# Attention layers on one core: probabilities become the weights, the output is evicted and transposed, the mask comes from two halves, and every queue gets a new order

## The chip, the cores and the metric

One NeuronCore of a Trainium2 chip runs the whole program in one launch. The metric is the device time of one execution in microseconds (us). Five queues run side by side and meet only at semaphores: TensorE (PE in the profile, with its weight loads as PEld), VectorE (DVE), ScalarE (ACT), GpSimd (POOL) and SyncE (SP), which starts most transfers.

## What is computed

The reference is a model of a few blocks: a cross-attention and a mixture of experts, a gated linear-attention block with position embeddings, and last six layers of windowed attention with a feed-forward each. The change lies in these six layers (x is 8 batches of 128 tokens of width 128):

```python
for i in range(DEPTH):          # 6
    x = attn_layer(shift_tokens(x), Wqkv[i], q_scale[i], k_scale[i], Wo[i]) + x
    x = ffn_layer(shift_tokens(x), ln_g[i], ln_b[i], W1[i], b1[i], W2[i], b2[i]) + x
```

`attn_layer` projects to 16 heads of 64, normalises and rotates q and k, and lets each window of 32 queries see its own 32 keys and the 32 before it, under a mask (a key after the query or more than 32 before it gets a huge negative score). Softmax, times the values, times `Wo`. `ffn_layer` is a layer norm, a gated GELU product of width 341, and `W2`.

## The kernel before, in words

The six layers are 48 **units**, one per layer and batch. Four batches are a **half**, for which the feed-forward runs once, so there are 12 halves. The loop `for u in range(-3, UNITS + 7)` stands at the end of each engine's program (POOL line 525, ACT 756, DVE 1193, PE 1669). Each engine walks the same u, with its own list of steps for several units at once: unit u + 2 is projected while u + 1 is transposed, u is scored and u - 1 is finished. The order of the steps is written out by hand for each engine; j = u % 4 says which of them belong to the half's feed-forward. Engines run their lists strictly in order, and each step waits for the semaphores that it names.

The steps of a unit n on TensorE, with the lines of the functions:

- `project` (1526): q and k, four products of 128x128 by 128x512 into banks 0 to 3; `project_v` (1537): the values, two such products into the two banks of the other pair (`pair(n)` is banks 4, 5 or 6, 7, by the parity of n).
- ACT `squares` (689), DVE `square_sums` (1077), `floor` (1083), ACT `norms` (713), DVE `norms` (1088): the norms of q and k. DVE `rotary` (1060) multiplies by the tables, POOL `rotate` (494) adds the two parts, POOL `scale_keys` (500) scales the keys. ACT's `norms` waits for DVE's `floor`.
- `transposed` (1549): q and k back into banks 0 to 3, four transposes a bank, evicted by `qkt_out`, on ACT for banks 0 to 2 (697) and on DVE for bank 3 (1144). `project` of the next unit waits for that eviction, bank by bank.
- `scores` (1561): two bf16 products of the identity with the mask (`band16`, 128x512) fill the unit's pair of banks; 64 products of 64 rows by 32 weight columns add the scores. Before it, `scores(n)` waits until the values of unit n + 1, which lie in the same banks, are evicted (`v_ready`, by `v_out`, DVE 1127 for the first half and ACT 683 for the second).
- DVE `maxima` (1109) and `negated` (1114), ACT `exps` (722, two heads at a time, 16 in all), DVE `sums_out` (1121, reciprocals), POOL `scale_probs` (488), `probs_transposed` (1591, four transposes for each of two banks), evicted by `pt_out` (DVE 1134, ACT 703).
- `attend` (1600): the values are the weights (64x64), the transposed probabilities stream, 64 and 32 columns at a time, so the output comes out transposed. Both halves e of the key rows write the same bank, in different partitions:

```python
value = d_vs[buf][rows_, 1, cols]
...
m = mm(bank[pair(n) + r][rows_, i * S + q0:i * S + q1], value, d_pt[rows_, r, i, q0:q1])
```

- `ot_out` (ACT 708, DVE 1139) evicts it, `out_projected` (1625) multiplies by `Wo` (eight products of 128 columns), DVE `residual` (1150) adds.
- The half's feed-forward: POOL `ffn_shift` (509), `mean` (1635), DVE `centred` (1156), ACT `normed_square` (735), `variance` (1642), ACT `normed_guess` (739: logarithm and exponential), DVE `newton` (1160) and `ffn_normed` (1164), `gates` (1646) and `values` (1655), ACT `gelu` (747) between two table loads, DVE `ffn_gate` (1173), `ffn_w2` (1661), DVE `ffn_out` (1183).
- `stage_x` (472) on POOL copies the shifted input of a unit to its place. SP's `stack_values` (387) starts four transfers per unit that lay the values out for the windows which cross halves; SP also loads the layers' weights.

Every float32 product is issued as two passes, so the profile counts two matmuls for one. Products go through the helpers of lines 1240 (`mm`) and 1243 (`transpose`), which is why the profile shows these two lines.

## Time and profile before

| | us |
|---|---|
| runs shown | 1297.43, 1299.67, 1303.65 |
| median of them | 1299.67 |
| the profiled execution | 1295.25 |
| its span, first to last instruction | 1293.4 |

The profile is of one execution, and all rows come from it. Its own time is 4.4 us under the median of the runs shown. Times in rows are from the start of the span. A timeline's line merges neighbouring instructions of one kind: start, time from the first start to the last end, engine, line, operation, output <- input, how many; idle time ahead of it and who ended it stand in brackets. The modelled end of a matmul lies some 0.1 to 0.2 us after the next one's start, so durations of TensorE are best taken from start to start.

### The profile page before, as it was taken

The page shows a single profiled execution, that of the slowest core. Times are in us where ns is not written, and L with a number is a line of the kernel's source. Part 1 is how long each engine was busy: PE and PEld are TensorE (multiplying, and loading weights), DVE is VectorE, ACT ScalarE, POOL GpSimd, SP SyncE. Part 2 cuts the span into 40 slices and gives each one's busy share as a digit, 9 for nine tenths or more (in the row PEclk, how much of TensorE's full clock was granted, in tenths as well). Part 3 has the DMA queues.
Part 4 walks back from the last instruction along what each step waited for, and adds up shares of the span by engine and source line. Part 5 has one row for each costly group of instructions (what it writes and reads, how often), then busy time and mean ns, then how long its engine had stood idle before and what let it go on. Part 6 is the DMA issues. An engine that isn't in the chain of part 4 may idle for free.

```text
span 1293.4 us, 38819 instructions
## 1 busy us (share of the span) xinstructions
PE 1198.2 (93%) x15530; PEld 825.1 (64%) x15530; DVE 975.3 (75%) x1864; ACT 789.1 (61%) x2649; POOL 657.0 (51%) x743
## 2 busy tenths in 40 slices
PE   5997999969976899999999999999999999999975
PEld 2875677646752577676767676766667676667662
DVE  5664433444677899898989898989989898989832
ACT  4763111123323678787877777787878777778751
POOL 5777650050003566565656465656656565646520
PEclk8888899979987899999999999999999999999986
DMA  4211221102330111131103111131113110111100
GB/s 153 61 55 52 63 62 33 48 1 98 130 131 16 34 36 34 35 100 51 35 19 103 48 35 34 35 97 38 35 35 100 42 44 18 52 51 35 35 3 16
DMA packets 41122, 67.97 MB, mean 53 GB/s; under 512 B 6758, under 2 KB 21100, under 8 KB 40188
## 3 DMA queue, kind: packets, MB, share of 16 engines
q1 hardware_dynamic: 36828, 57.19, 15.0%
q0 software_dynamic: 4128, 8.46, 2.3%
q8 instruction: 117, 1.92, 0.6%
q14 instruction: 49, 0.40, 0.1%
HBM read 31.55 MB, written 0.52 MB: 25 GB/s over the span
## 4 chain that ended last, share of the span: by engine, by line
PE 80%; DVE 12%; issue 3%; ACT 3%; POOL 1%; DMA 0%; DVEq 0%; SPq 0%; POOLq 0%; ACTq 0%
PE bank L1240 70%; PE bank L1243 11%; DVE ar L1070 1%; DVE ar L1073 1%; ACT ar L548 1%; DVE d_n L1096 1%; DVE ln_t L802 1%; DVE ln_t L800 1%; DVE d_ss L1080 1%; ACT ar L695 1%; DVE mx L1112 1%; DVE ar L835 1%; DVE xn L810 0%; DMA row<-rows 0%; POOL ar L498 0%
## 5 line engine op out<-in xcount | busy, mean ns | idle before, releaser
L1240 PE MATMUL bank<-ar 64*32 64x64 f32 (+7 forms) x12856 | 578.4, 237 | 18.4 <-DVE ar L1170 5.0
L1240 PEld LDWEIGHTS bank<-ar 64*32 64x32 f32 (+3 forms) x12856 | 474.7, 131 | 179.1 <-issue 164.1
L548 ACT ACTIVATE ar<-bank 128x512 f32<-128x512 f32 (+1 forms) x354 | 204.5, 609 | 183.0 <-PE bank L1243 152.3
L729 ACT ACTIVATE ar<-bank,nb,d_rq 128x64 f32<-128x64 f32 x768 | 308.7, 445 | 4.6 <-DVE nb L1118 4.0
L498 POOL TENSOR_TENSOR ar<-ar 128x512 f32<-128x512 f32 x192 | 244.0, 1274 | 130.8 <-DVE ar L1073 127.5
L1240 PE MATMUL bank<-ar,d_xs 128*128 128x512 f32 x576 | 288.6, 616 | 9.0 <-issue 4.2
L1243 PE MATMUL bank<-con,ar 128*128 128x128 f32 x1448 | 201.9, 284 | 23.5 <-DVE ar L1049 8.8
L1243 PEld LDWEIGHTS bank<-con,ar 128*128 128x128 f32 x1448 | 169.4, 145 | 66.5 <-issue 34.1
L729 ACT ACTIVATION_READ_ACCUMULATOR ar<-bank,nb,d_rq 128x1 f32 x768 | 189.6, 247 | 0.0
L1240 PEld LDWEIGHTS bank<-ar,d_xs 128*128 128x128 f32 x576 | 99.0, 193 | 91.7 <-issue 66.6
L1080 DVE TENSOR_REDUCE d_ss<-ar 128x8 f32<-128x512 f32 x192 | 130.5, 680 | 23.1 <-ACT ar L695 22.5
L436 POOL DMA_INDIRECT ar<-rpe,idx x128 | 122.1, 954 | 42.6 <-issue 42.6
L695 ACT ACTIVATE ar<-bank 128x512 f32<-128x512 f32 x192 | 115.8, 603 | 45.5 <-PE bank L1240 42.5
L492 POOL TENSOR_TENSOR ar<-ar,rsum 128x512 f32<-128x512 f32 x96 | 100.0, 1042 | 65.8 <-DVE rsum L1125 62.9
L1073 DVE TENSOR_TENSOR ar<-bank,d_tab 128x512 f32<-128x512 f32 x192 | 130.6, 680 | 0.0
L1070 DVE TENSOR_TENSOR ar<-bank,d_tab 128x512 f32<-128x512 f32 x192 | 129.0, 672 | 0.7 <-ACT ar L695 0.7
L507 POOL TENSOR_TENSOR ar<-ar,d_rn 128x512 f32<-128x512 f32 x96 | 102.3, 1086 | 17.0 <-DVE d_rn L1098 17.0
L483 POOL COPY d_xs<-xn 64x128 f32<-64x128 f32 x48 | 14.0, 293 | 171.9 <-DVE xn L810 122.8
L625 ACT ACTIVATE ar<-bank,b_b 128x512 f32<-128x512 f32 x32 | 22.0, 687 | 88.8 <-PE bank L1240 88.8
L1240 PE MATMUL bank<-xn,ar 128*128 128x512 f32 (+2 forms) x144 | 64.1, 591 | 6.9 <-DVE xn L810 6.5
L1112 DVE TENSOR_REDUCE mx<-bank 128x8 f32<-128x512 f32 x96 | 61.3, 679 | 1.1 <-PE bank L1240 1.1
L1096 DVE TENSOR_TENSOR d_n<-d_n,d_ss 128x32 f32<-128x32 f32 x48 | 60.5, 1260 | 1.7
(172 smaller groups left out, 1111.2 us busy)
## 6 DMA issues: line engine op xcount, KB each, us to landing
ar<-ar SPq DMA_DIRECT2D x192, 128.0 KB
ar<-w_qkv SPq DMA_DIRECT2D x6, 1536.0 KB, 7.3
ar<-ar SPq DMA_DIRECT2D x16, 512.0 KB, 2.9
ar<-e_w SPq DMA_DIRECT2D x16, 256.0 KB, 3.1
ar<-w_o SPq DMA_DIRECT2D x6, 512.0 KB, 4.1
ar<-rpe,idx POOLq DMA_INDIRECT x128, 2.5
ar<-w SPq DMA_DIRECT2D x6, 341.0 KB
ar<-w SPq DMA_DIRECT2D x6, 128.0 KB
```

The costliest lines, as they stand in the source:

```text
L436: pool.indirect_dma_start(c_pe[:, v, :], None, rpe, bass.IndirectOffsetOnAxis(ap=idx[:, v:v + 1], axis=0)) \
L492: pool.tensor_tensor(d_p[:, r], d_p[:, r], by, ALU.mult).then_inc(sem("p_scaled"), 1)
L498: pool.tensor_tensor(d_qk[:, c, :], d_t1[:, c, :], d_t2[:, c, :], ALU.add).then_inc(sem("rot_sum"), 1)
L507: pool.tensor_tensor(k, k, r, ALU.mult).then_inc(sem("keys"), 1)
L548: return act.activation(dst, src, ACT.Copy)
L695: act.activation(d_sq[:, c, :], f32v(c), ACT.Square).then_inc(sem("sq"), 1)
L729: e = act.activation(d_p[:, r, p, :], bank[pair(n) + r][:, p * KW:(p + 1) * KW], ACT.Exp, bias=nb8[:, r, p:p + 1], scale=d_rq[n % 2][:, 2 ...
L1070: dve.tensor_tensor(d_t1[:, c, :].rearrange("p (h d) -> p h d", d=DD), f32v(c).rearrange("p (h d) -> p h d", d=DD), d_tab[:, layer, c // 2 ...
L1073: dve.tensor_tensor(d_t2[:, c, :].rearrange("p (h z d) -> p h z d", z=2, d=DD // 2), src[:, :, ::-1, :], d_tab[:, layer, c // 2, 1].rearra ...
L1080: dve.reduce_sum(d_ss[:, 8 * c:8 * c + 8], d_sq[:, c, :].rearrange("p (h d) -> p h d", d=DD), AX.X) \
L1240: return pe.matmul(dst, lhs_t, rhs, start=start, stop=stop, **kw)
L1243: return pe.transpose(dst, src, ident[0:src.shape[0], 0:src.shape[0]])
```

## The change

In `attend` the transposed probabilities become the weights (64 rows by the 32 queries of one window) and the values stream (64 columns); each half e of the key rows writes its own bank, and the output has queries on partitions. It is evicted (`o_out`, one bank on DVE, one on ACT), transposed (`output_transposed`, eight transposes), and evicted again by `ot_out`, now both on DVE. The two mask products become products of 64 rows each: `query16` picks the mask row for each query, and each half of the rows holds a copy of the two kinds of rows. `qkt_out` 3 and `v_out` 0 go from DVE to ACT. Every engine's list is in a new order, banks of the feed-forward change, `project` 2 and 3 come before `project_v`, `scores` of the next unit and `probs_transposed` end TensorE's list, and `ffn_w2` moves from j = 2 to j = 1. POOL's `ffn_shift` runs one unit later than before. `w_o` is laid out for the new order of the output's columns. The diff, cut:

```diff
-MEAN_BANK, VAR_BANK, OUT_BANK = 0, 1, 7
-GATE_BANKS, VALUE_BANKS = (2, 7, 6), (1, 5, 0)
+MEAN_BANK, VAR_BANK, OUT_BANK = 2, 3, 2
+GATE_BANKS, VALUE_BANKS = (1, 4, 5), (6, 0, 2)
...
-    band = np.where(own == 0, np.concatenate([same, np.full((P, WINDOW), -MASKED)], 1), np.concatenate([before, same], 1))
+    band = np.where(first, np.concatenate([same, np.full((P, WINDOW), -MASKED)], 1), np.concatenate([before, same], 1))
+    q, k = i[None, :], i[:, None] % (P // 2)
+    query = np.where(q < WINDOW, k == q, k == WINDOW + q % WINDOW)
...
+        d_o, _ = carve(ar2, half2 + 4 * 4 * S + 2 * 4 * S, 2, N)
...
                 j = u % G
+                ffn_shift(u - 2, ("rot_sum", u + 1, 2), ("rot_sum", u + 1, 1), ("rot_sum", u + 1, 0), ("keys", u, 3))
+                if j == 3:
+                    stage_x(u + 2)
+                if j == 0:
+                    stage_x(u + 2)
+                scale_probs(u - 1, 0)
                 scale_probs(u - 1, 1)
-                if j == 1:
-                    stage_x(u + 2, ("p_scaled", u - 1, 1), ("rot_sum", u + 1, 0), ("p_scaled", u - 1, 0))
-                rotate(u + 1, 1)
                 if j == 2:
-                    stage_x(u + 2, ("rot_sum", u + 1, 1), ("p_scaled", u - 1, 1), ("rot_sum", u + 1, 0), ("p_scaled", u - 1, 0))
-                if j == 0:
-                    stage_x(u + 2, ("rot_sum", u + 1, 1), ("p_scaled", u - 1, 1), ("rot_sum", u + 1, 0), ("p_scaled", u - 1, 0))
-                rotate(u + 1, 2)
+                    stage_x(u + 2, ("p_scaled", u - 1, 1), ("p_scaled", u - 1, 0))
                 rotate(u + 1, 3)
                 scale_keys(u + 1, 2)
+                if j == 0:
+                    stage_x(u + 3, ("keys", u + 1, 2), ("rot_sum", u + 1, 3), ("p_scaled", u - 1, 1), ("p_scaled", u - 1, 0))
                 scale_keys(u + 1, 3)
-                ffn_shift(u - 1, ("keys", u + 1, 3), ("keys", u + 1, 2), ("rot_sum", u + 1, 3), ("rot_sum", u + 1, 2))
-                if j == 2:
-                    stage_x(u + 3)
-                scale_probs(u, 0)
                 rotate(u + 2, 0)
+                rotate(u + 2, 1)
+                rotate(u + 2, 2)
 
         @block.scalar
         def _(act):
...
             act.wait_ge(sem("consts_loaded"), 48)
-            for dst, src in ((ident16, ident), (band16, band), (causal16, causal)):
+            for dst, src in ((ident16, ident), (band16, band), (query16, query), (causal16, causal)):
                 copy(dst[:, :], src).then_inc(sem("masks16"), 1)
...
 
+            def o_out(n, e):
+                if unit(n):
+                    act.wait_ge(sem("o_ps"), n + 1)
+                    copy(d_o[:, e, :], f32v(pair(n) + e)).then_inc(sem(f"o_out{e}"), 1)
+
             def ot_out(n, r):
                 if unit(n):
-                    act.wait_ge(sem("ot_ps"), 2 * n + r + 1)
+                    act.wait_ge(sem("ot_ps"), nth("ot_ps", n, r))
                     copy(flat(d_ot[:, r]), f32v(pair(n) + r)).then_inc(sem("ot"), 1)
 
             def norms(n):
...
                 hl, j = u // G, u % G
+                v_out(u + 1, 1)
+                exps(u - 1, 1, 6, 8)
+                norms(u + 1)
+                if j == 1:
+                    normed_square(hl - 1)
+                    normed_guess(hl - 1)
+                qkt_out(u + 1, 0)
                 qkt_out(u + 1, 1)
                 pt_out(u - 1, 1)
-                norms(u + 1)
+                squares(u + 2, 0)
                 exps(u, 0, 0, 2)
-                if j == 1:
-                    normed_guess(hl - 1)
-                squares(u + 2, 0)
+                squares(u + 2, 1)
                 exps(u, 0, 2, 4)
+                o_out(u - 1, 1)
+                qkt_out(u + 1, 2)
+                exps(u, 0, 4, 6)
+                if j == 1:
+                    table(hl - 1, GELU_TABLES)
+                    gelu(hl - 1, 2)
+                qkt_out(u + 1, 3)
                 exps(u, 1, 0, 2)
-                ot_out(u - 1, 0)
-                exps(u, 0, 4, 6)
-                squares(u + 2, 1)
+                if j == 1:
+                    gelu(hl - 1, 0)
+                    gelu(hl - 1, 1)
+                squares(u + 2, 2)
+                if j == 1:
+                    table(hl - 1, TABLES)
                 exps(u, 0, 6, 8)
+                squares(u + 2, 3)
                 exps(u, 1, 2, 4)
                 exps(u, 1, 4, 6)
-                qkt_out(u + 1, 2)
-                exps(u, 1, 6, 8)
-                if j == 1:
-                    table(hl - 1, GELU_TABLES)
-                v_out(u + 2, 1)
-                if j == 1:
-                    gelu(hl - 1, 1)
-                    gelu(hl - 1, 0)
-                squares(u + 2, 2)
-                if j == 0:
-                    normed_square(hl - 1)
-                if j == 1:
-                    gelu(hl - 1, 2)
-                    table(hl - 1, TABLES)
-                squares(u + 2, 3)
-                qkt_out(u + 2, 0)
+                v_out(u + 2, 0)
 
         @block.vector
...
                 hl, j = u // G, u % G
-                v_out(u + 1, 0)
-                if j == 2:
-                    ffn_gate(hl - 1, 1)
-                sums_out(u - 1, 1)
-                if j == 2:
-                    ffn_gate(hl - 1, 2)
-                if j == 1:
-                    centred(hl - 1)
                 square_sums(u + 1, 2)
-                if j == 2:
-                    ffn_gate(hl - 1, 0)
-                rotary(u + 1, 2)
                 square_sums(u + 1, 3)
-                pt_out(u - 1, 0)
+                sums_out(u - 1, 0)
+                rotary(u + 1, 3)
                 if j == 2:
                     ffn_out(hl - 1)
+                sums_out(u - 1, 1)
                 floor(u + 1)
+                if j == 1:
+                    centred(hl - 1)
                 maxima(u, 0)
+                norms(u + 1)
+                negated(u, 0)
+                pt_out(u - 1, 0)
+                if j == 1:
+                    newton(hl - 1)
                 maxima(u, 1)
-                negated(u, 0)
+                if j == 1:
+                    ffn_normed(hl - 1)
+                rotary(u + 2, 0)
                 negated(u, 1)
-                rotary(u + 1, 3)
-                norms(u + 1)
-                if j == 1:
-                    newton(hl - 1)
+                o_out(u - 1, 0)
+                rotary(u + 2, 1)
+                if j == 1:
+                    ffn_gate(hl - 1, 2)
+                ot_out(u - 1, 0)
                 ot_out(u - 1, 1)
-                rotary(u + 2, 0)
                 square_sums(u + 2, 1)
+                rotary(u + 2, 2)
+                query_norms(u + 1)
+                if j == 1:
+                    ffn_gate(hl - 1, 1)
                 residual(u - 1)
                 if j == 1:
-                    ffn_normed(hl - 1)
-                sums_out(u, 0)
-                rotary(u + 2, 1)
-                qkt_out(u + 1, 3)
-                query_norms(u + 1)
+                    ffn_gate(hl - 1, 0)
                 square_sums(u + 2, 0)
 
...
                 for r in range(2):
-                    mm(f32v(pair(n) + r), ident16[:, :], band16[:, :].unsqueeze(1).broadcast_to([P, DH // 2, KW]),
+                    rows_ = slice(DD * r, DD * (r + 1))
+                    mm(f32v(pair(n) + r), query16[rows_, :], band16[rows_, :].unsqueeze(1).broadcast_to([DD, DH // 2, KW]),
                        start=True, stop=False)
                 for t in range(2):
                     for i in range(4):
...
                         cols = slice((4 * r + i) * DD, (4 * r + i + 1) * DD)
-                        for q0, q1 in ((0, 64), (64, 96), (96, 128)):
+                        for w in range(S // WINDOW):
+                            q = slice(w * WINDOW, (w + 1) * WINDOW)
                             for e in range(2):
                                 rows_ = slice(e * h, (e + 1) * h)
-                                if q0 == 64:
+                                if w == 2:
                                     value = d_vs[buf][rows_, 1, cols]
-                                elif (q0 == 0) == (e == 0):
+                                elif (w < 2) == (e == 0):
                                     value = v[rows_, e, cols]
                                 else:
                                     value = d_vs[buf][rows_, 0, cols]
-                                m = mm(bank[pair(n) + r][rows_, i * S + q0:i * S + q1], value, d_pt[rows_, r, i, q0:q1])
-                    m.then_inc(sem("ot_ps"), 1)
+                                m = mm(bank[pair(n) + e][q, cols], d_pt[rows_, r, i, q], value)
+                m.then_inc(sem("o_ps"), 1)
+
+            def output_transposed(n, e):
+
+                if not unit(n):
+                    return
+                pe.wait_ge(sem(f"o_out{e}"), n + 1)
+                for i in range(4):
+                    m = transpose(bank[pair(n) + e][:, i * S:(i + 1) * S], d_o[:, e, i * S:(i + 1) * S])
+                m.then_inc(sem("ot_ps"), 1)
 
             def out_projected(n):
 
...
                 hl, j = u // G, u % G
-                if j == 2:
-                    freed_half("gated", hl - 1, 1)
-                scores(u)
-                if j == 2:
-                    ffn_w2(hl - 1)
-                if j == 1:
-                    freed_norm("ln_centred", hl - 1)
                 transposed(u + 1, 0)
                 transposed(u + 1, 1)
-                if j == 2:
-                    freed_half("y_updated", hl - 1)
                 probs_transposed(u - 1, 1)
                 project(u + 2, 0)
-                if j == 1:
-                    freed(qkt_sem(1), u + 1, 1)
-                    variance(hl - 1)
+                project(u + 2, 1)
                 attend(u - 1)
-                if j == 1:
-                    freed_norm("ln_step", hl - 1, 3, 2)
-                project(u + 2, 1)
+                transposed(u + 1, 2)
+                if j == 1:
+                    freed("o_out1", u - 1)
+                    gates(hl - 1, 2)
+                transposed(u + 1, 3)
+                if j == 1:
+                    freed("rotated", u + 2, 0)
+                    values(hl - 1, 1)
+                output_transposed(u - 1, 0)
+                if j == 1:
+                    freed(qkt_sem(2), u + 1, 2)
+                    values(hl - 1, 2)
+                if j == 1:
+                    freed_half("gelu", hl - 1, 2)
+                output_transposed(u - 1, 1)
+                if j == 1:
+                    freed("rotated", u + 2, 1)
+                    gates(hl - 1, 0)
+                if j == 1:
+                    freed_half("gated", hl - 1, 2)
+                project(u + 2, 2)
+                if j == 1:
+                    freed_both("ot", u - 1)
+                    gates(hl - 1, 1)
+                project(u + 2, 3)
+                if j == 1:
+                    freed_half("gelu", hl - 1, 1)
                 out_projected(u - 1)
-                transposed(u + 1, 2)
-                transposed(u + 1, 3)
                 project_v(u + 2, 0)
+                if j == 1:
+                    freed("p", u, 0)
+                    values(hl - 1, 0)
                 project_v(u + 2, 1)
                 if j == 0:
                     mean(hl - 1)
                 if j == 1:
-                    freed(qkt_sem(2), u + 1, 2)
-                    gates(hl - 1, 0)
-                    freed("p", u, 1)
-                    gates(hl - 1, 1)
-                    values(hl - 1, 2)
-                    gates(hl - 1, 2)
-                if j == 1:
-                    freed_half("gelu", hl - 1, 0)
-                project(u + 2, 2)
-                if j == 1:
-                    freed("v_ready0", u + 2)
-                    values(hl - 1, 1)
-                project(u + 2, 3)
-                if j == 1:
-                    values(hl - 1, 0)
-                if j == 1:
-                    freed_half("gelu", hl - 1, 2)
+                    ffn_w2(hl - 1)
+                scores(u + 1)
                 probs_transposed(u, 0)
+                if j == 0:
+                    variance(hl - 1)
 
 def kernel(**inputs):
     import concourse.bacc as bacc
...
-    of_output = [4 * i + 2 * e + r for r in range(2) for i in range(4) for e in range(2)]
-    w_o = a["L1_ffn_Wo"].reshape(L, DH, DD, D)[:, of_output]
+    w_o = a["L1_ffn_Wo"].reshape(L, DH, DD, D)[:, of_values]
```

## Rows read from the trace of the kernel before

**Rows 1.** Page, part 1: span and busy time of each engine.
```profile
span 1293.4 us, 38819 instructions
PE 1198.2 (93%) x15530; PEld 825.1 (64%) x15530; DVE 975.3 (75%) x1864; ACT 789.1 (61%) x2649; POOL 657.0 (51%) x743
```

**Rows 2.** Timeline of PE, one unit, mask to mask: start, us, work, count.
```profile
471.02 0.60 PE L1240 MATMUL bank<-band,ident 128*128 128x512 bf16 x2
471.55 1.57 PE L1240 MATMUL bank<-ar 64*32 64x32 f32 x128
473.04 1.53 PE L1243 MATMUL bank<-con,ar 128*128 128x128 f32 x12
474.41 1.11 PE L1240 MATMUL bank<-ar,d_xs 128*128 128x512 f32 x2
475.45 2.99 PE L1240 MATMUL bank<-ar 64*64 64x64 f32 x96
478.37 1.12 PE L1240 MATMUL bank<-ar,d_xs 128*128 128x512 f32 x2
479.34 2.01 PE L1240 MATMUL bank<-ar 128*128 128x128 f32 x16
481.18 1.04 PE L1243 MATMUL bank<-con,ar 128*128 128x128 f32 x8
482.05 3.60 PE L1240 MATMUL bank<-ar,d_xs 128*128 128x512 f32 x8
485.49 0.60 PE L1243 MATMUL bank<-con,ar 128*128 128x128 f32 x4
485.93 0.59 PE L1240 MATMUL bank<-band,ident 128*128 128x512 bf16 x2
```

**Rows 3.** Timeline of PE: masks four units apart, and the shortest scores.
```profile
803.43 0.59 PE L1240 MATMUL bank<-band,ident 128*128 128x512 bf16 x2
...
852.77 1.46 PE L1240 MATMUL bank<-ar 64*32 64x32 f32 x128
854.16 1.53 PE L1243 MATMUL bank<-con,ar 128*128 128x128 f32 x12
...
873.36 0.59 PE L1240 MATMUL bank<-band,ident 128*128 128x512 bf16 x2
```

**Rows 4.** Timeline of PE in the last units: waits for one eviction.
```profile
1241.78 0.66 PE L1243 MATMUL bank<-con,ar 128*128 128x128 f32 x4
1243.21 2.99 PE L1240 MATMUL bank<-ar 64*64 64x64 f32 x96 [0.78 <-ACT ar L548]
1247.08 2.02 PE L1240 MATMUL bank<-ar 128*128 128x128 f32 x16 [0.88 <-DVE ar L1142]
```

**Rows 5.** Windows, one unit: us, then busy PE, PEld, DVE, ACT, POOL.
```profile
823.27:838.49 15.22, 15.15 (x285) 10.82 (x279) 14.58 (x29) 11.93 (x44) 9.27 (x11) 1.00 0.17 41
```

**Rows 6.** Timeline of ACT: two probabilities' exponentials, square, logarithm, exponential of the norm.
```profile
826.20 0.39 ACT L729 ACTIVATE ar<-bank,nb,d_rq 128x64 f32<-128x64 f32 x1
...
826.96 0.59 ACT L695 ACTIVATE ar<-bank 128x512 f32<-128x512 f32 x1
...
851.64 0.62 ACT L553 ACTIVATE ln_s<-ln_c 128x512 f32<-128x512 f32 x1
...
857.57 0.68 ACT L559 ACTIVATE ln_y<-bank,fix 128x512 f32<-128x512 f32 x1
858.28 0.63 ACT L561 ACTIVATE ln_y<-ln_y 128x512 f32<-128x512 f32 x1
```

**Rows 7.** Timeline of DVE: floor, free and behind POOL; centring of the norm.
```profile
808.89 0.17 DVE L1086 TENSOR_SCALAR d_ss<-d_ss 128x32 f32<-128x32 f32 x1
...
823.88 0.70 DVE L1086 TENSOR_SCALAR d_ss<-d_ss 128x32 f32<-128x32 f32 x1
...
850.29 0.69 DVE L794 TENSOR_TENSOR ln_c<-ar,bank 128x512 f32<-128x512 f32 x1
```

**Rows 8.** Groups by line and shape, from 400 us: POOL scaling the probabilities.
```profile
L492 POOL TENSOR_TENSOR ar<-ar,rsum 128x512 f32<-128x512 f32 x94 | 98.0, 1042 | 65.7 <-DVE rsum L1125 62.9
```

44 lines of the change are left out of this document (26 added, 18 removed).

## The prediction

> **What bounds the kernel now.** I read the page's busy times first: TensorE is busy 93% of the span, VectorE 75%, ScalarE 61% [rows 1]. Shares over a whole program hide stages, so next come the windows of the trace over one unit (one batch of one layer) of the six attention layers, which fill the span from about 400 us on. There TensorE is busy 15.15 of 15.22 us, VectorE 14.58, ScalarE 11.93 [rows 5]. So TensorE binds, and VectorE stands so close behind that a shorter TensorE cannot be cashed in without asking who is second. Third, the timeline of TensorE from one mask product to the next: 14.91 us, one group starting where the last ends [rows 2]. The reader should see the 2.92 us of `attend` (475.45 to 478.37), the longest thing that is not a projection. Last, the masks four units apart: 873.36 - 803.43 = 69.93 us [rows 3]. A group of four units also holds one feed-forward half with 11 wide products (mean, variance, six for gates and values, three for W2). One of these costs 3.44/4 = 0.86 us (482.05 to 485.49, eight passes, two to a product) [rows 2], so work is 4 x 14.91 + 11 x 0.86 = 69.10 and all waits together are 0.83 us a group. There are 48 units, so 12 such groups.
>
> **The change, part by part, on TensorE.** `attend` today has 96 passes in 2.92 us, 30.4 ns each [rows 2]. After, it has 64 products of two passes, 128, with 64x32 weights and 64 columns streaming, each half of the rows into its own bank. `scores` is that shape already: 128 passes, 1.39 us at best and 1.49 in the unit shown [rows 2, 3]; a quarter of its passes have 32 columns instead of 64. Lower end 1.39; upper end of that analogy 1.49 x 64/56 = 1.70; the far end is today's own rate, 128 x 30.4 ns = 3.89. I take 1.47, since the shape, the tile pattern and the bank pattern are those of `scores`. What the trace excludes is passes one after another: a 128-column pass takes 0.87/8 = 0.109 us, so 64 columns need some 0.055, and 128 of them would be 7 us against 1.39; the passes overlap some fivefold.
>
> The Trainium skill (TensorE: Matmul & The Clock Gate, LDWEIGHTS) says that a weight load takes its columns over 1.2 in ns, 27 ns for 32 columns; 128 in a row would be an estimated 3.4 us, so `attend` would grow by 0.5 instead of shrinking by 1.45. The 128 equal loads of `scores`, done in 1.39 us, speak against taking them in a row.
>
> Eight transposes more are 0.87 us (481.18 to 482.05 are eight) [rows 2]. The two mask products take 0.53 us now; from halves of the rows they can run side by side, as the passes of `scores` on the two halves do: 0.27. Bounds 0.27 and 0.53, plus a switch of the tile shape.
>
> The same skill (TensorEngine Tiling (Array Packing), Tiling Modes) says that changing the tiling mode drains the engine, and the new mask adds a mode. The projection ahead of `attend`, which is followed by such a change, takes 1.04 against 0.86 for a plain one; by that the mask's gain would be about 0.1 instead of 0.26 wherever TensorE is not already empty at that point.
>
> Sum for a unit: -2.92 + 1.47 + 0.87 - 0.26 = -0.84, so 14.07 of work; a group 4 x 14.07 + 9.46 = 65.74. If TensorE alone decided, 12 x (69.93 - 65.74) = 50 us would go.
>
> **What it adds beside TensorE.** Two evictions more per unit (`o_out`). VectorE gives the first half of the values and the fourth block of transposed keys to ScalarE and takes `o_out` 0 and `ot_out` 0: nothing net. ScalarE goes from six evictions to eight, 2 x 0.6 = 1.2 us on 11.93: 13.1 of about 14.9, hidden as long as what it evicts is not waited for at once. The copy of the mask factor at the start is one ScalarE instruction, well under 0.5 us.
>
> **The waits that the new order makes.** The price of TensorE waiting for one eviction stands in the last units, where nothing covers it: 0.78 us for one on ScalarE, 0.88 for one on VectorE [rows 4]; I use 0.85.
> (1) `scores(u+1)` now stands straight behind `project_v(u+2, 1)`, in whose bank it writes, and waits for both `v_out`. Today two projections and a transpose group, 1.72 + 0.44 us, lie between. In two units of a group nothing does: 2 x 0.85 = 1.70. Behind it in the queue stand the scores and the transposed probabilities, for which VectorE's maxima and so ScalarE's exponentials wait.
> (2) In the third unit the mean covers that (0.86), but itself waits for POOL's `ffn_shift`, now behind the third `rotate`: 0 to 0.7, I take 0.2.
> (3) In the feed-forward unit `variance` stands ahead of the transposes. Its input comes after the last exponentials (0.76 a pair [rows 6]), the reciprocal, the floor (0.17), centring (0.69) [rows 7] and a square (about 0.6): some 2.4 us after the mask starts, when TensorE is through with mask, scores and transposes at 0.3 + 1.4 + 0.44 = 2.15: a wait of 0.25. Then ScalarE does logarithm and exponential (0.68 + 0.63 [rows 6]) before the `qkt_out` that frees the first projection's bank: 1.3 + 0.85 against 12 transposes of 1.37, 0.8 short. And `gates` 2 waits for `o_out` 1 behind only one transpose group: 0.85 - 0.44 = 0.4. Together 1.45, with 1.0 and 2.5 as bounds.
> (4) Elsewhere the covers are just long enough: 0.87 us of transposes over `o_out` (0.85), 1.72 of projections over the two `ot_out` (two copies as wide as the square, 0.59 [rows 6], and a handover). Today's small waits are 0.83; I keep 0.4, bounds 0 and 0.83.
> The transfers that stack the values issue in the same order from SP, and the values are wanted two whole units later, some 29 us; wo and W1/W2 are waited for where they were. Costed at nothing; with that cover gone it would be a landing per unit.
>
> Sum: 65.74 + 1.70 + 0.20 + 1.45 + 0.40 = 69.49 against 69.93: -0.44 a group, -5.3 over 12. In the tail, where every step waits for the one before, the two last units get one more eviction and eight transposes against a shorter `attend`: 0.85 + 0.87 - 1.45, about +0.3 each; for that and the longer chain of handovers there I put +1.3. **-4 us.** The profiled execution took 1295.25 us (span 1293.4 and 1.85 around it), so 1291.3 by its time; the median of the runs shown is 1299.67, and I give the time on that footing: 1295.7. About 0.5%, 6.5 us, is what a measurement of this kernel can tell from no change.
>
> **Rivals.**
> - *Only wait (1) stays.* The feed-forward waits fall under other work, and the small ones vanish: 65.74 + 1.70 = 67.44, -2.5 a group, -30: about 1270. For it: VectorE and ScalarE have idle time left. Against: (3) is written into the order of three queues.
> - *The floor is held up (slower).* `floor(u+1)` now follows the reciprocals that release POOL's `scale_probs`. Today it takes 0.17 us free and 0.70 when POOL is at work [rows 7], and the scaling lasts 1.04 [rows 8]. ScalarE's `norms` waits for it and stands ahead of `qkt_out` 0, which TensorE's first projection needs with under 0.1 us to spare. It decides from the point where POOL's first scaling ends later than the second reciprocal, so when POOL runs some 0.15 us late: then 0.2 us in three units and 1.0 in the feed-forward unit, 1.6 x 12 = 19: about 1315. For it: POOL has a shift, and in three units of four a staging, ahead of the scaling. Against: `rotary`, two instructions of the width of the centring (0.69 [rows 7]), lies between the two reciprocals.
> - *`attend` keeps its rate per pass.* 3.89 instead of 1.47, 48 x 2.42 = 116 us: about 1412. Against it: `scores`.
>
> **How the numbers follow.** The forecast (waits eat most of the gain) 60%, its own range 1283 to 1306 by the bounds of (2) to (4) and of `attend`; 24 points of it lie below 1293, 36 within 0.5%. Only wait (1): 13%. Floor: 22%. Old rate: 4%. One point for the change doing nothing that shows. So faster 0.37, same 0.37, slower 0.26. The range goes from near the first rival to near the second, 1275 to 1314.
>
> **What would show it.** In the changed profile: 128 passes of `attend` in 1.4 to 1.7 us; mask pairs in about 0.3; TensorE idle some 0.85 ahead of the masks of two units in four, released by ScalarE's copy of the values; a feed-forward unit with waits at `variance`, the first projection and `gates` 2; TensorE's busy share down from 15.15 in 15.22 to some 14 in 15. Wrong: `attend` near 2.9 or above, masks following the values without a wait, or a group of four under 68 or over 71 us.

## The result, and the profile after

The changed kernel takes 1390.53 us (median of 5 runs, 1387.69 to 1396.94) against 1299.71 for the kernel before beside it: ratio 1.0699, 95% interval 1.0667 to 1.0732. It is slower by 91 us, far outside the range given. Its profiled execution has a span of 1395.1 us. First the page of the changed kernel: the busy line, two DMA queues and the shares of the chain that ended last.

```profile
PE 1212.8 (87%) x17450; PEld 810.8 (58%) x17450; DVE 920.6 (66%) x1864; ACT 874.2 (63%) x2768; POOL 647.2 (46%) x743
...
q1 hardware_dynamic: 36828, 57.26, 13.9%
...
q8 instruction: 132, 2.16, 0.7%
...
PE 70%; ACT 12%; issue 8%; DVE 7%; POOL 2%; DMA 0%; SPq 0%; DVEq 0%; POOLq 0%; ACTq 0%
```

TensorE's share has fallen from the 93% of [rows 1], as forecast, and nobody has taken its place: no engine is above 87%, and "issue", time in which an engine waited for nothing that the profile shows, has 8% of the chain. The timeline of TensorE over two plain units, to be read beside [rows 2] (start, duration, operation, count, and in brackets the idle time ahead and its releaser):

```profile
863.34 1.96 PE L1255 MATMUL bank<-ar,d_xs 128*128 128x512 f32 x4
865.24 1.48 PE L1255 MATMUL bank<-ar 64*32 64x64 f32 x128
866.65 1.97 PE L1258 MATMUL bank<-con,ar 128*128 128x128 f32 x16
868.45 2.08 PE L1255 MATMUL bank<-ar,d_xs 128*128 128x512 f32 x4
870.37 1.95 PE L1255 MATMUL bank<-ar 128*128 128x128 f32 x16
872.15 1.88 PE L1255 MATMUL bank<-ar,d_xs 128*128 128x512 f32 x4
874.81 0.39 PE L1255 MATMUL bank<-band,query 64*128 64x512 bf16 x2 [0.78 <-ACT ar L552]
875.13 1.56 PE L1255 MATMUL bank<-ar 64*32 64x32 f32 x128
...
881.74 1.31 PE L1258 MATMUL bank<-con,ar 128*128 128x128 f32 x10
883.81 0.81 PE L1258 MATMUL bank<-con,ar 128*128 128x128 f32 x6 [0.77 <-issue]
...
890.63 0.39 PE L1255 MATMUL bank<-band,query 64*128 64x512 bf16 x2 [0.78 <-ACT ar L552]
890.95 1.13 PE L1255 MATMUL bank<-ar 64*32 64x32 f32 x95
894.49 0.46 PE L1255 MATMUL bank<-ar 64*32 64x64 f32 x33 [2.41 <-issue]
```

The first eight lines are what was forecast: 128 passes of `attend` in 866.65 - 865.24 = 1.41 us, a mask pair in 875.13 - 874.81 = 0.32, a wait of 0.78 for ScalarE's copy of the values ahead of the mask. The last line was not: in the middle of `scores`, after 95 equal passes, TensorE stands for 2.41 us, released by nothing. The waits of TensorE over the layers (us in total, times, longest) show how much that is:

```profile
PE bank L1255 <- issue: 44.7, 25, 3.5
PE bank L1255 <- ACT ar L552: 27.9, 40, 2.3
PE bank L1258 <- issue: 7.6, 7, 2.1
PE bank L1255 <- ACT ar L762: 6.9, 9, 1.1
```

52 us of such stops, where the kernel before has 1.5 in the same view. They are not spread at random. Two windows from one stop to the next (busy us and instructions of PE, PEld, DVE, ACT, POOL; granted clock; DMA):

```profile
816.89:825.21 8.32, 6.50 (x128) 4.94 (x128) 3.81 (x10) 4.32 (x13) 3.92 (x5) 0.81 0.09 24
883.81:894.49 10.68, 7.49 (x128) 4.88 (x127) 6.74 (x15) 7.34 (x29) 7.00 (x9) 1.00 0.14 32
```

A window also counts what lies on its edges. Between the starts of the two stopped products there are, in both cases, 127 products, 127 weight loads and 2 waits of TensorE's sequencer: 256 TensorE instructions from stop to stop. Numbering TensorE's records of the whole trace in order, with these waits, the 28 stops of more than 1 us inside a group between 460 and 1360 us all stand at numbers that leave 66 or 67 when divided by 256. The page's queue q8 moves instructions in packets of 2.16 MB / 132 = 16 KB, and 16 KB / 256 is 64 bytes. So TensorE's instructions come in blocks of 256, and at some of the seams, the borders between two blocks, the next block is not there. In the first window the mean granted clock is 0.81: TensorE, which had stood for 2.4 us, was granted the lower of its two levels (1.2 and 2.4 GHz) for a part of it. In the second, behind a stop of 0.77 us, it is 1.00.

The Trainium skill (Runtime: NRT & Kernel Launch, Instruction fetch mechanics) says that instructions arrive in 16 KiB blocks of 256, fetched one ahead by the sequencer's own DMA queue, and that crossing a boundary is mostly hidden. The trace agrees with the block, and not with the hiding: `attend` and `scores` run 256 instructions each in 1.4 us, and the shortest distance between two q8 packets in the layers of this trace is 3.31 us.

Where did the 101.7 us between the two profiled executions go? From the masks of the trace: ten groups of four units take 783.2 us against 701.0 (+82.2), the last four units and what follows them +6.9, the first group +0.4, and the layers begin 12.3 later, behind stages that the change does not touch (the last layer norm ahead of them starts at 406.0 against 393.8; in the experiments' profiles at 395 to 405, so this part varies, and why is not shown).

### The profile page after: what moved, and what is told of

It reads as the page before. It is cut to its first block, busy times and chain, and to the rows that moved or that the text cites. A ratio compares the mean times of both kernels' runs of the same rounds, so it can differ in the third digit from the quotient of the medians.

```text
span 1395.1 us, 42688 instructions
## 1 busy us (share of the span) xinstructions
PE 1212.8 (87%) x17450; PEld 810.8 (58%) x17450; DVE 920.6 (66%) x1864; ACT 874.2 (63%) x2768; POOL 647.2 (46%) x743
## 3 DMA queue, kind: packets, MB, share of 16 engines
q8 instruction: 132, 2.16, 0.7%
## 4 chain that ended last, share of the span: by engine, by line
PE 70%; ACT 12%; issue 8%; DVE 7%; POOL 2%; DMA 0%; SPq 0%; DVEq 0%; POOLq 0%; ACTq 0%
PE bank L1255 57%; PE bank L1258 13%; ACT ar L552 3%; ACT ar L738 2%; POOL ar L502 2%; ACT ar L762 1%; ACT L738 1%; ACT L754 1%; ACT L762 1%; ACT ln_y L563 1%; DVE ar L1195 1%; ACT ln_y L565 1%; DVE ar L1080 1%; DVE ar L1083 1%; ACT ar L699 0%
## 5 line engine op out<-in xcount | busy, mean ns | idle before, releaser
L1255 PE MATMUL bank<-ar 64*32 64x64 f32 (+4 forms) x14392 | 523.1, 239 | 71.3 <-issue 44.9
L1255 PEld LDWEIGHTS bank<-ar 64*32 64x32 f32 (+1 forms) x14392 | 403.7, 119 | 211.4 <-issue 157.2
L552 ACT ACTIVATE ar<-bank 128x512 f32<-128x512 f32 (+1 forms) x450 | 256.7, 610 | 143.4 <-PE bank L1258 88.8
L1255 PE MATMUL bank<-ar,d_xs 128*128 128x512 f32 x576 | 292.0, 621 | 14.6 <-ACT ar L552 10.0
L1258 PE MATMUL bank<-con,ar 128*128 128x128 f32 x1832 | 266.0, 298 | 25.8 <-DVE ar L1059 8.8
L1258 PEld LDWEIGHTS bank<-con,ar 128*128 128x128 f32 x1832 | 227.8, 153 | 72.8 <-issue 34.7
L738 ACT ACTIVATION_READ_ACCUMULATOR ar<-bank,nb,d_rq 128x1 f32 x768 | 182.7, 238 | 0.0
L1090 DVE TENSOR_REDUCE d_ss<-ar 128x8 f32<-128x512 f32 x192 | 121.7, 675 | 0.0
L1122 DVE TENSOR_REDUCE mx<-bank 128x8 f32<-128x512 f32 x96 | 65.7, 685 | 61.7 <-PE bank L1255 61.5
L1157 DVE COPY ar<-bank 128x512 f32<-128x512 f32 x96 | 61.7, 680 | 5.1 <-PE bank L1258 5.1
```

Of the source, the lines that this page charges most:

```text
L552: return act.activation(dst, src, ACT.Copy)
L738: e = act.activation(d_p[:, r, p, :], bank[pair(n) + r][:, p * KW:(p + 1) * KW], ACT.Exp, bias=nb8[:, r, p:p + 1], scale=d_rq[n % 2][:, 2 ...
L1090: dve.reduce_sum(d_ss[:, 8 * c:8 * c + 8], d_sq[:, c, :].rearrange("p (h d) -> p h d", d=DD), AX.X) \
L1255: return pe.matmul(dst, lhs_t, rhs, start=start, stop=stop, **kw)
L1258: return pe.transpose(dst, src, ident[0:src.shape[0], 0:src.shape[0]])
```

## The experiments

"Stops" are waits that the profile releases by "issue", and "count" is TensorE's instructions from the seam at which the stops stand to a unit's mask, modulo 256. The four units of a group are called mean, feed-forward, third and last, by what lies in them. A unit or group without a stop is called clean; a cover is work put between a step and the one that waits for it; fillers are instructions added only to move the count. Experiments 1 to 7, 10 and 12 are one run each, the others medians of 4 to 6. The kernel before, measured beside them, took 1298.7 to 1302.0 us.

**1. The new `attend` alone.** The order of before with products of the new shape; output transposes and the second eviction left out.

```
-  for q0, q1 in ((0, 64), (64, 96), (96, 128)):
-      m = mm(bank[pair(n) + r][rows_, i * S + q0:i * S + q1], value, d_pt[rows_, r, i, q0:q1])
+  for w in range(S // WINDOW):
+      m = mm(bank[pair(n) + e][q, cols], d_pt[rows_, r, i, q], value)
```

> The kernel before with the new shape of attend alone (64 products, probabilities as weights, each half of the key rows into its own bank), in the old order; the second eviction and the transposes are left out, so what follows attend works on numbers that are not the attention's. Theory A (TensorE's instructions arrive too late: each product of two passes is four instructions, 256 of them run off in 1.4 us, and the next block of instructions is not there): attend takes 1.4 us where it runs through, but in some units TensorE stops 1 to 3 us in the middle of a group with no releaser; 48 x 1.5 = 72 us of work go and 30 to 75 come back as such stops, 1255 to 1300 us. Theory B (the new order's waits cost the time, the shape of attend does not): no such stops beyond the few of before, 1228 to 1240 us.

Measured 1328.1, slower, and above the range of either theory, though `attend` is shorter by over 1 us wherever it runs through. The waits of TensorE:

```profile
PE bank L1240 <- issue: 36.4, 21, 4.8
PE bank L1240 <- DVE ln_t L802: 19.9, 11, 2.0
PE bank L1240 <- DVE ar L1142: 18.7, 14, 1.9
PE bank L1240 <- ACT ar L548: 13.5, 14, 1.2
```

Two things follow. The shape alone makes the stops, in the old order too. And a unit without a stop takes 14.79 us against 14.9: the saving turns into waits for VectorE and ScalarE, which stand close behind. This is what theory A, which took the 72 us of saved work as gained, had wrong: next to nothing of it was to be had in the old order.

**2. Both bursts in two halves**, with a projection or a transpose group between.

```
+  attend(u - 1, 0)
   project(u + 2, 1)
-  attend(u - 1)
+  attend(u - 1, 1)
...
-  scores(u + 1)
-  probs_transposed(u, 0)
+  scores(u + 1, lambda: probs_transposed(u, 0))
```

> The changed kernel with attend cut in two halves with a projection between, and scores cut in two halves with the transposed probabilities between: the same instructions, spread out. Theory A: a block of 256 instructions now spans at least 2.3 us at attend, so the stops at attend shrink or go and those at scores shrink; 1320 to 1365 us against 1391. Theory B: the same waits stay and the split adds some 0.3 us a unit: 1385 to 1410.

Measured 1408.65, with as many waits for "issue" (31 over the layers beside 32, 41.7 us beside 52) and longer units: outside the feed-forward unit the clean ones take 15.9 to 16.6 us beside 15.1 to 15.5. Theory A missed. That a few instructions between two halves of 128 do not stretch a block enough is argued from this.

**3. Half of the products of `attend` left out** (`for i in range(2)` for `range(4)`).

> The changed kernel with half of attend's products left out (heads i = 2 and 3 of each group), everything else as it is: 128 instructions and some 0.7 us of TensorE a unit less. Theory A: the stops at attend go, those at scores stay; the time falls by more than the work left out (34 us), to 1310 to 1350. Theory B: the units wait on other engines, the work left out is worth at most its 34 us: 1357 to 1385.

Measured 1323.4, inside the expectation. Stops fall from 52 us to some 14, and units without one are as long as in the changed kernel (15.08, 15.49, 25.7). So half of `attend`'s streaming is worth nothing by itself in these units, and the loss comes with its instructions.

**4. A cover over the values.** The next unit's first two transposes move ahead of the scores, and ScalarE's eviction of the transposed q and k waits for the scores.

> The changed kernel with the transposes of the first two blocks of q put ahead of the scores of the unit before, so that 0.87 us of work lies between the last projection of values and the scores that wait for their eviction. By the wait (1) of the prediction: the 0.78 us ahead of the masks of two units in four go, 24 x 0.78 = 19 us less, 1365 to 1380 if the stops in the middle of groups stay as many. If those stops decide (theory A) and move with the order: anywhere from 1350 to 1400, with the 0.78 us waits gone all the same.

Measured 1347.3, below both ranges. The 0.78 us waits are gone, as expected, and plain units take 14.14 to 14.25 instead of 15.07; 34.5 us of stops remain of 52.

**5. The stops moved.** 128 tiny TensorE instructions once, ahead of the layers.

> The changed kernel with 128 more TensorE instructions once, ahead of the six layers (64 products of one column, some 4 us), nothing else. Theory A (instructions come in blocks of 256, and a block that is run off in under some 3.4 us leaves TensorE without the next one): the units in which TensorE stops in the middle of a group are other ones than in the changed kernel, since the same groups now fall at other places of the blocks, while the units without a stop keep their 15.1 us; the total 1340 to 1420. Theory C (the stops come from something in the units themselves, such as loads of the weights or the engines' waits): the same units stop, total 1394 to 1396.

Measured 1389.8: the same time, but other units are hit, and the clean ones keep their 15.1 us. That said only that the places move with the count; the use of it came with experiment 9.

**6 and 8. Fewer instructions.** The first two windows of `attend` as one product of 64 weight columns (192 instructions instead of 256); 8 also has the cover, and in the feed-forward unit ScalarE's evictions of the two blocks of q ahead of its logarithm.

> The changed kernel with attend's first two windows as one product of 64 weight columns, as they see the same values: 48 products in place of 64, 192 instructions in place of 256, the same result. Theory A: a block that holds all of attend now also holds 32 transposes and a projection and lasts over 4 us, so the stops at attend go and those at scores stay: 1320 to 1350. Theory C: as before within 15 us, 1376 to 1405.

> Three edits to the changed kernel: the transposes ahead of the scores (as in e4_cover_values), attend with 48 products, and in the feed-forward unit ScalarE's evictions of the first two blocks of q ahead of the norm's logarithm and exponential, so that the first projection does not wait for them. Without stops a group of four would be some 69.3 us (14.2 + 14.2 + 15.8 + 25.1) against 69.9 before. Theory A: stops at attend gone, those at scores left, some 10 units: 1295 to 1320, within 1.5% of the kernel before. If the stops do not go: 1330 to 1350.

Measured 1390.55 and 1349.9 (ratio 1.0403, 1.0336 to 1.047). Stops fell to about a third (15.7 us) and to 10.1 us, as theory A had it, the times did not, for `attend` went back to its old duration. The timeline of 6, and the groups by shape of the same 96 passes:

```profile
815.31 2.87 PE L1255 MATMUL bank<-ar 64*64 64x64 f32 x96
818.11 1.97 PE L1258 MATMUL bank<-con,ar 128*128 128x128 f32 x16
```

```profile
L1255 PE MATMUL bank<-ar 64*32 64x64 f32 x64 | 1.8, 218 | 0.0
L1255 PE MATMUL bank<-ar 64*64 64x64 f32 x32 | 1.1, 221 | 0.0
```

2.80 us for 96 passes are 29 ns each, near the 30.4 of [rows 2]. In the changed kernel a pass is 1.41/128 = 11 ns. It is not the width of the weights alone: the first 32 passes here, with 64 weight columns, take 815.31 to 816.39, 34 ns each, but the 64 behind them have 32 weight columns and 64 streaming, the very shape of the changed kernel, and take 816.39 to 818.11, 27 ns each. What differs for these is the order. The merged loop has the windows outermost, so the products in a row write the same partitions, and only the two halves e of the rows take turns: passes start two at a time, the next two 55 to 58 ns later, as in the kernel before. In the changed kernel the four windows and the two halves take turns, eight combinations of rows and output partitions, and up to 26 passes in a row start some 7 ns apart. So the rate seems to follow how many combinations take turns; that is argued from these traces, as no run changes the order alone.

**7. The mask of full rows put back.**

> The changed kernel with the mask from two products over all 128 rows, as before. The prediction has the halves at 0.26 us a unit where TensorE binds; here mask and scores follow a wait for the values, so the scores come 0.2 us later in each unit: 48 x 0.2 = 10 us more, 1395 to 1405, if the stops stay where they are (the same number of instructions); the stops may shift with it by some 10 us either way.

Measured 1388.7, where 10 us more than the changed kernel were expected; units without a stop are up to 0.2 us longer (the third 15.21 for 15.08), and the stops the same. What the mask's edit saves in a clean unit is too small to see in the time.

**9 and 10. The count set by halves.** Six gate and value products of the feed-forward half are cut into column parts, 76 instructions more in a group; tiny instructions ahead of the layers, 104 in 9 and 44 in 10, shift the count.

```
-  mm(bank[GATE_BANKS[c]][0:F_ROWS[c], :], d_w1[:, a:a + F_ROWS[c]], d_xnf)
+  for s0, s1 in (PARTS5 if c == 2 else PARTS4):
+      m = mm(bank[GATE_BANKS[c]][0:F_ROWS[c], s0:s1], d_w1[:, a:a + F_ROWS[c]], d_xnf[:, s0:s1])
```

> All work is done; the six gate and value products of a feed-forward half are cut into four column parts (one into five), which adds 76 TensorE instructions to a group of four units at no column more, and 104 tiny instructions once ahead of the layers shift the count. Theory A (TensorE runs dry where a block of 256 instructions is run off in under about 3.4 us, and the blocks begin at a fixed count): by the clean units of the changed kernel this count puts the middle of every attend near a block boundary, no block is under 3.8 us, against some 15 in the changed kernel; so the stops vanish, every unit is clean, group 71.35 plus up to 0.4 for the cuts: 12 x 1.4 to 1.8 above the kernel before and a longer tail, 1316 to 1330. Theory B (the stops come from the number of instructions or from the DMA engines being loaded, wherever the boundaries lie): more instructions, so as many stops, 1385 to 1400. Theory C (the time is the order and the waits, the stops are hidden): 1385 to 1395 with fewer stops.

> The same kernel as the one with the middle of every attend at a block boundary, but with 44 tiny instructions ahead of the layers instead of 104, so that the boundaries lie near the ends of attend or in the scores: about 29 blocks under 3.4 us. Theory A: about twice the stops of the changed kernel, 1410 to 1470. Theory B and C: the same time as the kernel with 104, since the instructions are the same but for 60 tiny ones: within 5 us of it.

Measured 1395.6 and 1379.4: theory A's times were missed, in both. But 76 more instructions make a group half a block longer than whole blocks, so each second group of experiment 9 has nearly the same counts, and the groups take 74.5 to 75.0 and 80.7 to 83.0 us in turn: the mean's unit 15.5 or 21, the feed-forward unit 29 or 25.7. Collected over the changed kernel and experiments 5, 7, 9 and 10, duration in us against count, the shortest where there are several:

```
count at the mask    6      34     62     90     118    140    168    190    212    246
mean's unit          19.8   20.9   17.8   15.5   15.5   15.5   15.5   17.7   16.8   20.6
count                18     46     74     95     118    140    168    190    218    246
feed-forward unit    28.9   29.1   29.2   25.7   25.7   25.7   25.6   25.7   26.8   28.7
```

Equal instructions, 15.5 or 21: the seam's place decides. My theory had the wrong condition. A block need not be run off in 3.4 us; its fetch can also come late. In blocks that end without a stop a q8 packet starts mostly 0.3 to 2 us after TensorE enters the block, in the middle about 1 us. Experiment 9 entered one at 725.88, at the head of the output projection, and the packet started only at 731.25, 1.04 us after the wait for the values had ended at 730.21, when the some 210 instructions of `scores` left in the block were already running off. Why it is late there (the packet before had started 4.1 us ahead of the entry) the trace does not show.

**11 and 12. Cover, the two copies ahead of the logarithm, the count set by halves (11) or not (12).**

> All work is done: attend of the change as it is (32-column weights), the first two transposes moved ahead of the scores as a cover for the copy of the values, ScalarE's two copies of transposed keys ahead of the logarithm in the feed-forward unit, and the cut gate and value products with 102 tiny instructions ahead that put the middle of every attend near a block boundary. Theory A: no stops; clean group by the units of the cover kernel 70.67 less about 1.0 to 1.5 for the logarithm that no longer stands ahead of the copies, plus up to 0.4 for the cuts: 69.2 to 70.0 against 69.93: 1290 to 1305, about the kernel before. Theory B (stops stay): 1340 to 1350.

> The same as the one before without the cut products and without the tiny instructions, so the boundaries drift through the units as in the changed kernel. Theory A: some 14 to 19 blocks under 3.4 us and their stops, as in the cover kernel, 25 to 30 us of them and half clock behind; clean feed-forward unit shorter by 1.0 to 1.5: 1325 to 1345. Theory B: the same time as with the cut products, within 5 us.

Measured 1319.2 (ratio 1.0161, 1.0135 to 1.0186), between the two theories, and 1339.7, inside theory A's range. Of ten groups of 11 six take 69.8 to 71.5 us, about the length of before, the others 72.8 to 73.8, with a stop in the feed-forward unit. The two kernels differ only in the cutting of products and in 102 tiny instructions ahead of the layers, and lie 20 us apart.

**13. Half of the instructions of `attend` with all its products**, on kernel 12: probabilities and values kept in bfloat16, one pass a product.

> The order with the cover and the two copies ahead of the logarithm, count not set; transposed probabilities and values are kept in bfloat16, so attend takes 64 passes of one each instead of 128 of two (the products are the same, their operands rounded). A unit falls from 640 to 512 TensorE instructions and the dense stretch at attend from 256 to 128. Theory A: a block of 256 can no longer lie inside attend, so stops remain only around the scores: a third to a half of the cover kernel's, attend near 0.75 us, units of 13.6 to 14.3: 1265 to 1310. Rival (TensorE no longer binds in these units, so the shorter attend gives nothing and the stops at the scores remain): 1310 to 1335.

Measured 1318.65 (ratio 1.0133, 1.0082 to 1.0183), inside the rival's range. 64 passes take some 0.8 us, there are fewer stops, and units without one take what they take in 12: 15.84, 25.34, 14.25 and 14.13. The rival's point holds there: TensorE no longer sets these units.

**14 and 15. The count set in every group**, in the cover's order (14) and in the change's own (15), with the products behind `attend` cut into six or four parts and the output projection into two.

> The order with the cover over the values and with ScalarE's two copies ahead of the logarithm, all work done; parts cut as in the cover-and-phase kernel, and the products behind attend of the mean's unit as well, so that a group is 11 times 256 instructions and the masks lie at 171, 178, 171 and 43 in every group, inside the clean stretches of this order (23 to 187, 106 to 212, 23 to 179, 39 to 185). Theory A: every group 15.87 + 25.53 + 14.26 + 14.15 = 69.8 to 70.3 against 69.93 before: 1294 to 1306, no difference that can be measured. Theory B: 1315 to 1325 as with the half-set count.

> The change's own order and all of its work; in two units of a group (the mean's and the last) the products behind attend are cut into column parts (no column more), which brings a group of four units to 2816 TensorE instructions, 11 times 256, and 54 tiny instructions ahead of the layers set the count at the first mask. In the runs so far the duration of a unit follows from the count of TensorE instructions at its mask, modulo 256, alone: the mean's unit 15.48 us for counts 84 to 184 and up to 22.5 elsewhere, the feed-forward unit 25.7 for 89 to 195 and up to 31.9, the third 15.07 for 12 to 185 and up to 18.7, the last 15.08 for 84 to 184 and up to 20.9. Here the four masks lie at 122, 130, 47 and 174 (plus or minus 2) in every group. Theory A (the stops are the instruction supply): every group 71.3 to 71.8, no stop over 1 us after the second group, and the time is the order's own price, 12 x 1.4 to 1.9 plus the ends and the stages ahead: 1316 to 1332. Theory B (the stops move to other places when the count is set): group 75 or more, 1355 to 1395.

Measured 1369.6 (ratio 1.0516, 1.0482 to 1.055) and 1385.9 (1.0651, 1.0606 to 1.0695), both far outside theory A, for a reason of my own making (1385.9 lies in theory B's range, without theory B's stops). Kernel 15 has no stop of over 1 us after 495 us until the tail; each group takes 76.4 to 77.3. But the cut parts cost passes (the timeline of its mean's unit):

```profile
660.74 2.81 PE L1255 MATMUL bank<-ar,d_xs 128*128 128x84 f32 x24
663.38 3.72 PE L1255 MATMUL bank<-ar 128*128 128x64 f32 x32
666.94 2.86 PE L1255 MATMUL bank<-ar,d_xs 128*128 128x84 f32 x24
669.63 1.30 PE L1255 MATMUL bank<-ar,mean_w 128*128 128x104 f32 x10
```

24 passes of 84 columns take 2.64 us and 32 of 64 take 3.56: 0.11 us a pass, as with 128 columns. The fillers are (18.84 - 15.48) + (16.95 - 15.08) = 5.2 us a group. In 14 the mean's unit also kept a stop in four groups, those in which a layer begins: it took 21.1 to 31.0 us there against 19.5, at a count of 169. In the last layer's first group, at the same count, it took 19.7 without a stop.

**16 and 17. The count set again, with parts of 128 columns** and, in 16, 62 tiny instructions a group.

```
+  PIECES = {0: [4] * 6, 3: [1, 1, 4, 4, 4, 4]}
-  project(u + 2, 2)
+  project(u + 2, 2, pieces[2])
...
+  for _ in range(tiny):
+      mm(bank[pair(n) + 1][0:32, 0:1], ident16[:, 0:32], band16[:, 0:1])
```

> The change's own order and all of its work, the instruction count set again, but with fillers that cost little: in the run before it the cut products cost 5.2 us a group, since a pass with 128 weight columns took 0.11 us with 64 or 84 columns as well as with 128, and it had no stop left. Here products are only cut into parts of 128 columns, and 31 tiny instructions pairs stand ahead of the last unit's output projection (about 0.8 us a group). A group is 11 times 256 instructions; the masks lie at 150, 112, 41 and 168. Theory A (the change's loss is the stops and 17 us of order): no stop over 1 us after the second group, group 71.3 + 0.8 + up to 0.3: 72.1 to 72.6, so 1330 to 1345, of which some 9 are the fillers. Theory B (the 1386 of the run before was the change's own price, and the fillers were free): group 75 or more, 1365 to 1390.

> The order with the cover over the values and ScalarE's two copies ahead of the logarithm, all work done, count set with parts of 128 columns alone (two parts of 64 in one gate product): masks at 180, 117, 158 and 54 in every group, plus or minus 2, inside the clean stretches of this order. Theory A: groups of 15.87 + 25.5 + 14.26 + 14.15 = 69.8, up to 70.2 for the cuts, against 69.9 to 70.7 before: 1295 to 1308, the kernel before within what can be measured; so the whole loss of the change is accounted for by stops and by two waits that can be covered. Theory B (this order keeps a loss of its own beside the stops): 1315 or more.

Kernel 16 is the change, order, work and products, with the count in the right place: 1336.3 us (ratio 1.0274, 1.0226 to 1.0323) against 1390.5. Theory A's time held; its "no stop" did not quite. The waits over the layers, beside the 44.7 us of after:

```profile
PE bank L1255 <- ACT ar L552: 32.4, 48, 2.3
PE bank L1255 <- issue: 11.4, 6, 2.7
```

Six of ten groups take 72.42 to 72.47; in the other four, 73.4 to 74.9, a stop is left, once in eight units, where a layer begins. Its timeline and the DMA of that stretch:

```profile
573.19 1.97 PE L1258 MATMUL bank<-con,ar 128*128 128x128 f32 x16
574.99 0.39 PE L1255 MATMUL bank<-ar,d_xs 128*128 128x128 f32 x2
577.65 1.72 PE L1255 MATMUL bank<-ar,d_xs 128*128 128x128 f32 x14 [2.27 <-issue]
```

```profile
q1 hardware_dynamic: 179, 1.61, 65.3%
...
q8 instruction: 1, 0.02, 0.8%
```

q1 is at 65% with the next layer's weights, and the instruction packet of that block starts 3.26 us after its entry; at the same place one group on, without weights, 0.39 us after it. The ten groups agree: at this place the packet starts 2.3 to 3.8 us after the entry in the four groups in which 1.0 to 1.4 MB move in the 4 us behind it, and 0.2 to 0.9 us in the six in which next to nothing moves; the last layer's first group, behind which no weights follow, is one of the six. That the packet stood behind the weights is argued from this, not tried.

Kernel 17, the cover's order with the count set, came to 1315.5 (ratio 1.0126, 1.0082 to 1.017), 7 above theory A's range and by its number in theory B's. But its groups without a stop take 69.84 to 70.08, as theory A has it and as before; four groups have the stop at the layer's weights and take 72.9 to 73.5, which the expectation did not have, and together these are 12.7 us above four clean groups; without them the run would be near 1303, an estimate, inside theory A's range. No kernel here beats the kernel before.

## Why the prediction was wrong

**The step that failed** is the first sum, "-2.92 + 1.47 + 0.87 - 0.26": it costs `attend` by how fast TensorE can run it, and has no term for how fast its instructions arrive. They come in blocks of 256; where no stop followed, a fetch mostly began 0.3 to 2 us after a block was entered, ahead of stops up to 8 us, and in the layers of no run here did two fetches begin within 3.3 us. The change doubles the bursts that run against this: before, only `scores` runs 256 instructions in 1.4 us; now `attend` does too. The rows were there before (page, and groups by shape of TensorE):

```profile
q8 instruction: 117, 1.92, 0.6%
```

```profile
L1240 PE MATMUL bank<-ar 64*32 64x64 f32 x4608 | 72.2, 226 | 1.2 <-issue 1.2
```

The 1.2 us are two stops in `scores`, of 0.56 and 0.69 us, released by issue; a third of 0.34 us stands in a group of transposes, and all three leave 67 when divided by 256. I passed over them.

Its size, by the ten middle groups: 783.2 us after, where ten times 71.33, the sum of the clean units of after (15.48 + 25.70 + 15.08 + 15.07), would be 713.3. So 783.2 - 713.3 = **70 us are stops** and what follows them (52 us of standing over the layers, then transposes at the lower clock: 16 in 3.13 us, 817.26 to 820.39, at a granted clock of 0.56, instead of 1.80), and 713.3 - 701.0 = **12 us are the order's**. Kernel 16 has the same order and work: its ten groups take 731.4 us, 52 less than after. What it has above 713.3 are its fillers, 72.43 - 71.33 = 1.1 us a group, and the 7 us by which four groups exceed 72.43.

**The terms that were there.** Single durations and waits came out close, the sum of a group did not, and that is a second step that was off, of about 1.8 us a group:
- `attend` 1.41 (1.47 taken), mask pair 0.32 (0.27), wait for the values 0.78 (0.85), wait of the mean 0.15 (0.2). Wait (4) has no row of its own in the clean units. The prediction's 0.055 us for 64 columns, half of a pass of 128, does not hold with 128 weight columns (0.11, experiment 15); the 1.47 did not rest on it.
- The plain unit of work is 15.07 - 0.78 = 14.29 instead of 14.07. The sum left the six projections as they were, 1.04 + 0.97 + 3.44 = 5.45 us in [rows 2]; in the new order, two and two between narrower groups, they take 1.90 + 1.92 + 1.88 = 5.70.
- The feed-forward unit's waits were named in part. The timeline of a clean one in the changed kernel:

```profile
762.15 1.98 PE L1255 MATMUL bank<-ar,d_xs 128*128 128x512 f32 x4 [0.61 <-ACT ar L552]
...
766.49 1.09 PE L1255 MATMUL bank<-ar 128*85 128x512 f32 x2 [0.35 <-ACT ar L552]
...
774.98 2.05 PE L1255 MATMUL bank<-ar 128*128 128x128 f32 x16 [0.71 <-ACT ar L762]
```

  0.61 for the first projection (0.8 forecast) and 0.35 for `gates` 2 (0.4) are there, the 0.25 at `variance` isn't, and 0.71 is the output projection behind a gelu, which no step had. The sum, 1.67, is near the 1.45 taken. The unit is 25.7 all the same, where the terms gave 14.07 + 10 x 0.86 + 1.45 = 24.1: its ten wide products take 9.1 us instead of 8.6, and the plain work between them, cut into shorter groups, 14.9 instead of 14.07.
- So a group is 71.33 without stops, where 69.49 was forecast and the ten groups of before average 70.1: the order alone would have been slower than before by about 1%, not the same.

**The rivals.** "`attend` keeps its rate per pass" gave 1412, nearest to the measured time, and is refuted: the rate is 11 ns, the loss lies elsewhere. "The floor is held up": it never was. `floor` takes 0.13 to 0.20 us in all 48 units, where before it took up to 1.06. "Only wait (1) stays" is refuted by the feed-forward unit. The rule of the Trainium skill (TensorE: Matmul & The Clock Gate, LDWEIGHTS), by which `attend` would have taken an estimated 3.4 us, is not borne out by 1.41. The rate of 11 ns that the prediction took from `scores` held in the changed kernel, whose loop in `attend` has the order of `scores`; experiment 6 has the same shape in another order at 27 ns, which no rival had. What the prediction had right ahead of time is that VectorE stands close behind: experiments 1, 3 and 13 show that a TensorE made shorter by 0.6 to over 1 us a unit gains next to nothing in clean units.

## What to carry to other kernels

Count instructions as well as columns: where a change makes a dense run of small products, lay the run over the blocks of 256 and ask whether each next block can be there in time, whether a wait stands ahead of the run, and what else the DMA engines move just then. Where small products run side by side, look at how many combinations of rows and output partitions take turns before products are merged. An idle time that nothing releases, in the middle of equal instructions, is read by counting the instructions from one to the next. And a saving on the binding engine is worth at most the distance to the second one.

## What was not expected of the hardware

- With equal work, a unit took 15.5 or about 21 us by its instruction count modulo 256; the clean ones repeat to 0.1 us. Where a layer's weights were moving, the same count (150, experiment 16) gave 16.5 to 18.0 instead of 15.5.
- A late instruction packet was in several places followed by a second stop one block on, as at 816.89 and 825.21.
- A pass with 128 weight columns took 0.11 us with 64, 84 or 128 columns streaming. A pass with 32 weight columns (64 rows, 64 columns streaming) took 11 ns where eight combinations of rows and output partitions took turns, and 27 ns where two did.
- Still open: what holds a packet back until a wait inside its block has ended, when the one before had started over 4 us earlier.
